# 16-head attention loops: softmax sums turned by transposes, inverted at 112x8, and spread by eight narrow products

**Profile.** The page is one execution under the profiler, slowest core; times in us unless marked ns, Lnnn a source line. Parts: engine busy times, 40 slices in busy tenths (PEclk is TensorE's granted clock), DMA queues, the critical chain, the costliest instruction groups (busy, mean ns, idle before and its releaser), DMA issues. The chain is left out here.

```text
span 3750.7 us, 96944 instructions
## 1 busy us (share of the span) xinstructions
PE 3321.1 (89%) x40742; PEld 2446.1 (65%) x40742; DVE 2533.2 (68%) x3627; ACT 2094.4 (56%) x3894; POOL 1151.3 (31%) x1140
## 2 busy tenths in 40 slices
PE   7876999999998569999999994689999999999989
PEld 5664777777777556777777762456666666666655
DVE  5844677777764347777777746577878787878751
ACT  4511566665654124666665644467776767676733
POOL 0034221221220442221221200155454545555530
PEclk9977999999999788999999996799999999999989
DMA  7735556655652335545545510100000000000000
GB/s 200 207 93 160 155 155 165 167 150 159 172 142 45 97 109 137 134 121 125 138 118 123 138 33 0 32 25 17 25 17 25 17 26 23 20 25 17 17 17 10
DMA packets 134105, 333.74 MB, mean 89 GB/s; under 512 B 56259, under 2 KB 78347, under 8 KB 133675
## 3 DMA queue, kind: packets, MB, share of 16 engines
q1 hardware_dynamic: 130539, 321.11, 32.5%
q0 software_dynamic: 3136, 6.46, 0.5%
HBM read 162.39 MB, written 17.17 MB: 48 GB/s over the span
## 5 line engine op out<-in xcount | busy, mean ns | idle before, releaser
L2150 POOL TENSOR_TENSOR l_S<-l_S,l_shift 125x448 f32<-125x448 f32 (+1 forms) x416 | 461.4, 1147 | 329.2 <-ACT l_shift L2382 326.7
L1466 ACT ACTIVATE L1a_probs<-ps 125x448 f32<-125x448 f32 x768 | 383.7, 544 | 203.5 <-PE ps L1366 190.1
L1466 ACT ACTIVATE L2a_probs<-ps 125x448 f32<-125x448 f32 x768 | 383.1, 544 | 203.8 <-PE ps L1366 190.5
L1499 DVE TENSOR_REDUCE L2a_chunk_max<-ps 112x1 f32<-112x1000 f32 x256 | 301.1, 1196 | 150.3 <-PE ps L1325 149.9
L1499 DVE TENSOR_REDUCE L1a_chunk_max<-ps 112x1 f32<-112x1000 f32 x256 | 300.9, 1196 | 136.6 <-PE ps L1325 136.1
L2363 ACT ACTIVATE ctx_stats<-ps 125x512 f32<-125x512 f32 (+1 forms) x416 | 248.3, 597 | 180.0 <-PE ps L2208 170.8
L2260 PE MATMUL ps<-l_S,l_z 125*128 125x448 f32 x768 | 344.1, 545 | 0.0
L2427 DVE TENSOR_REDUCE l_norms<-ctx_stats 125x8 f32<-125x512 f32 (+1 forms) x416 | 268.3, 676 | 77.7 <-ACT ctx_stats L2363 77.7
L2453 DVE SCALAR_TENSOR_TENSOR l_S<-ps,l_neg_cols,l_inv_norms 125x448 f32<-125x448 f32 x384 | 256.3, 680 | 81.4 <-PE ps L2229 76.8
L1325 PE MATMUL ps<-L1a_keys,L1a_queries 98*112 98x500 f32 x768 | 264.8, 427 | 46.8 <-DVE L1a_chunk_max L1499 20.7
L1325 PE MATMUL ps<-L2a_keys,L2a_queries 96*112 96x500 f32 x768 | 264.4, 427 | 47.0 <-DVE L2a_chunk_max L1499 20.3
(11 more groups left out here) (494 smaller groups left out, 7100.9 us busy)
## 6 DMA issues: line engine op xcount, KB each, us to landing
L1a_keys<-L1a_k_hi SPq DMA_DIRECT2D x256, 187.5 KB
L2a_keys<-L2a_k_hi SPq DMA_DIRECT2D x256, 187.5 KB
L1a_ctx_T<-in_ctx_T SPq DMA_DIRECT2D x32, 750.0 KB, 6.2
xn<-L_valid SPq DMA_DIRECT2D x32, 750.0 KB, 7.7
L1a_keys<-L1a_k_lo SPq DMA_DIRECT2D x128, 187.5 KB
L2a_ctx_T<-in_ctx_T SPq DMA_DIRECT2D x32, 750.0 KB, 6.4
L2a_keys<-L2a_k_lo SPq DMA_DIRECT2D x128, 187.5 KB
a_ctx_N<-in_ctx_N SPq DMA_DIRECT2D x32, 672.0 KB
```

Source lines behind the costliest of these rows:

```text
L1466: nc.scalar.activation(probs[t % NPR][:, h * HQ // 2:(h + 1) * HQ // 2], s.ps[0:KP, i % 3, 0:HQ // 2], ACT.Exp).then_inc(probs_made, 1)
L1499: ins = nc.vector.tensor_reduce(chunk_max[:, n, 0:1], product, AX.XY, ALU.max)
L2150: nc.gpsimd.tensor_tensor(S[b % 2][0:r, t, :], S[b % 2][0:r, t, :], shift[0:r, :], ALU.add)\
```

**Starting point.**

| | before |
|---|---|
| time, median of 3 runs | 3732.46 us |
| span of the profiled execution | 3750.7 us |
| TensorE busy | 3321.1 us (89%) |
| VectorE busy | 2533.2 us (68%) |
| ScalarE busy | 2094.4 us (56%) |
| GpSimd busy | 1151.3 us (31%) |
| reciprocal of the sums (L1527) | 32 per layer, median 1548 ns |
| multiplication by the inverses (L1529) | 32 per layer, median 392 to 393 ns |

**Task.**

```python
# L1 (masked, with biases) and L2 (neither), for each of the 32 batches
scores = jnp.einsum('bhqd,bhkd->bhqk', qh, kh) / jnp.sqrt(jnp.float32(D_K))
attn = jax.nn.softmax(scores, axis=-1)          # exp(scores - max) / sum over the 1500 keys
out = jnp.einsum('bhqk,bhkd->bhqd', attn, vh)
...
return out @ Wo.T + bo
```

**Modification.** The item "sums" of step 5 becomes two transposes of acc (112 columns each), which put the sums of four heads into columns 8, 40, 72 and 104 of each 128; VectorE inverts these 112x8 values into inv. A new item "spread" of step 7 makes eight products of 112 columns: the weights are one column of inv repeated 32 times, the moving side is the 112x112 identity. VectorE then multiplies acc by the spread inverses out of PSUM. The loop has one scratch item more per batch; sum_rows and the semaphore normed go.

```diff
--- before.py
+++ after.py
@@ -1026,6 +1026,7 @@
     step_items[1].append(("values", 1, 0))
     step_items[3].append(("values", 1, 1))
     step_items[5].append(("sums", -1, 0))
+    step_items[7].append(("spread", -1, 0))
     step_items[10].append(("keys", 3, 0))
     step_items[11] += [("turn", 1, 0), ("keys", 3, 1)]
 
@@ -1041,7 +1042,7 @@
         scratch += of_batch(b, before_scores)
         for t in range(KT):
             scratch += of_batch(b, step_items[t])
-    scratch += [("sums", B - 1, 0)]
+    scratch += [("sums", B - 1, 0), ("spread", B - 1, 0)]
     place = {item: k for k, item in enumerate(scratch)}
     made = {item: k + 1 for k, item in enumerate(scratch)}
     by_dve, by_act = {}, {}
@@ -1085,7 +1086,6 @@
         wq, wk, wv = sb("wq", [D, D]), sb("wk", [D, D]), sb("wv", [D, D])
         bias_q, bias_k = sb("bias_q", [D, 1]), sb("bias_k", [D, 1])
         head_mask, group_mask = sb("head_mask", [D, H16]), sb("group_mask", [D, HPG])
-        sum_rows = sb("sum_rows", [D, 4, 32])
         q_dram = nc.dram_tensor(f"{layer}_q", [3, D, TOK], F32, kind="Internal").ap()
         valid = s.xn
         if masked:
@@ -1103,7 +1103,7 @@
         max_col = sb("max_col", [RW, RT])
         max_hi, max_lo = sb("max_hi", [RT, 2, RW], F32R), sb("max_lo", [RT, 2, RW], F32R)
         probs = [sb(f"probs{n}", [KP, HQ]) for n in range(NPR)]
-        acc, inv = sb("acc", [D, 4 * SQ]), sb("inv", [D, 4 * SQ])
+        acc, inv = sb("acc", [D, 4 * SQ]), sb("inv", [RW, 2, 4])
 
         q, q_hi, q_lo = heads_out[:, 0, :], heads_out[:, 1, :].bitcast(F32R), heads_out[:, 2, :].bitcast(F32R)
         if masked:
@@ -1117,8 +1117,7 @@
         neg_moved = [sem(f"neg_moved{n}") for n in range(NKB)]
         k_hi_made, k_lo_made, queries_made, max_made, hi_split, row_moved, scores_made = (
             sem(n) for n in ("k_hi_made", "k_lo_made", "queries_made", "max_made", "hi_split", "row_moved", "scores_made"))
-        probs_made, probs_used, acc_taken, normed = (
-            sem(n) for n in ("probs_made", "probs_used", "acc_taken", "normed"))
+        probs_made, probs_used, acc_taken = (sem(n) for n in ("probs_made", "probs_used", "acc_taken"))
         weights_loaded, mask_loaded, quads_loaded, zeroed, cut, prep, q_product, q_made, q_split = (
             sem(n) for n in ("weights_loaded", "mask_loaded", "quads_loaded", "zeroed", "cut", "prep", "q_product",
                              "q_made", "q_split"))
@@ -1283,7 +1282,7 @@
                 pool.wait_ge(queries_made, b * G + G)
 
             pool.wait_ge(ones_set, NQ + 4)
-            pool.wait_ge(prep, 3)
+            pool.wait_ge(prep, 2)
             for b in range(B):
                 for n in range(2):
                     take_keys_lo(b, n)
@@ -1333,14 +1332,25 @@
                 pe.wait_ge(max_made, b + 1)
                 nc.tensor.transpose(s.ps[0:RT, bank(item), 0:RW], max_col[:, :], s.ident[0:RW, 0:RW]).then_inc(products, 1)
 
-            def spread_sums(item):
+            def turn_sums(item):
                 kind, b, n = item
                 wait_for_banks(pe, item)
-                if b == 0:
-                    pe.wait_ge(prep, 3)
                 pe.wait_ge(acc_taken, b + 1)
-                nc.tensor.matmul(s.ps[:, bank(item), 0:4 * SQ], sum_rows[:, :, :].rearrange("p j i -> p (j i)"),
-                                 acc[:, :], start=True, stop=True).then_inc(products, 1)
+                for half in range(2):
+                    mm = nc.tensor.transpose(s.ps[0:RW, bank(item), half * D:(half + 1) * D],
+                                             acc[:, half * RW:(half + 1) * RW], s.ident[:, :])
+                mm.then_inc(products, 1)
+
+            def spread_inverses(item):
+                kind, b, n = item
+                wait_for_banks(pe, item)
+                pe.wait_ge(scratch_dve, by_dve[("sums", b, 0)])
+                for n in range(2 * 4):
+                    half, j = n // 4, n % 4
+                    mm = nc.tensor.matmul(s.ps[32 * j:32 * j + 32, bank(item), half * RW:(half + 1) * RW],
+                                          inv[:, half, j:j + 1].broadcast_to([RW, 32]), s.ident[0:RW, 0:RW], start=True,
+                                          stop=True, skip_group_check=True)
+                mm.then_inc(products, 1)
 
             def make(item):
                 if item[0] == "keys":
@@ -1351,8 +1361,10 @@
                     score_rows(item)
                 elif item[0] == "turn":
                     turn(item)
+                elif item[0] == "sums":
+                    turn_sums(item)
                 else:
-                    spread_sums(item)
+                    spread_inverses(item)
 
             def scores(b, t, h):
                 i = (b * KT + t) * 2 + h
@@ -1410,7 +1422,8 @@
                         make(item)
             for n in range(KT - GT, KT):
                 values(B - 1, n)
-            spread_sums(("sums", B - 1, 0))
+            turn_sums(("sums", B - 1, 0))
+            spread_inverses(("spread", B - 1, 0))
 
         @block.scalar
         def _(act):
@@ -1442,7 +1455,7 @@
             def take_acc(b):
                 act.wait_ge(probs_used, b * KT + KT)
                 if b:
-                    act.wait_ge(normed, b)
+                    act.wait_ge(scratch_dve, by_dve[("spread", b - 1, 0)])
                 nc.scalar.activation(acc[:, :], s.ps[:, 3, 0:4 * SQ], ACT.Copy).then_inc(acc_taken, 1)
 
             if masked:
@@ -1519,15 +1532,22 @@
                 nc.vector.tensor_tensor(max_lo[:, b % 2, :], turned, max_hi[:, b % 2, :].bitcast(F32), ALU.subtract)\
                     .then_inc(scratch_dve, 1)
 
+            def invert(item):
+                kind, b, n = item
+                dve.wait_ge(products, made[item])
+                if b:
+                    dve.wait_ge(products, made[("spread", b - 1, 0)])
+                turned = s.ps[0:RW, bank(item), 0:2 * D].rearrange("p (h c) -> p h c", h=2)
+                nc.vector.reciprocal(inv[:, :, :], turned[:, :, DK:D:32]).then_inc(scratch_dve, 1)
+
             def norm(item):
                 kind, b, n = item
                 dve.wait_ge(products, made[item])
                 if b == 0:
                     dve.wait_ge(terms_stored, 96)
-                nc.vector.reciprocal(inv[:, :], s.ps[:, bank(item), 0:4 * SQ]).then_inc(scratch_dve, 1)
-                dve.wait_ge(scratch_dve, by_dve[item])
                 nc.vector.tensor_tensor(heads_out[:, :, b * SQ:(b + 1) * SQ], acc[:, :].rearrange("p (c q) -> p c q", c=4),
-                                        inv[:, :].rearrange("p (c q) -> p c q", c=4), ALU.mult).then_inc(normed, 1)
+                                        s.ps[:, bank(item), 0:4 * SQ].rearrange("p (c q) -> p c q", c=4), ALU.mult)\
+                    .then_inc(scratch_dve, 1)
 
             def empty(item):
                 if item[0] == "keys":
@@ -1537,6 +1557,8 @@
                 elif item[0] == "turn":
                     split_maxima(item)
                 elif item[0] == "sums":
+                    invert(item)
+                elif item[0] == "spread":
                     norm(item)
 
             if masked:
@@ -1564,7 +1586,6 @@
             dve.wait_ge(cut, 2)
             nc.vector.tensor_reduce(group_mask[:, :], head_mask[:, :].rearrange("p (g h) -> p h g", h=HPG), AX.X,
                                     ALU.add).then_inc(prep, 1)
-            nc.vector.tensor_copy(sum_rows[:, :, :], bcast(s.ident[:, DK:D:32], 32, 2)).then_inc(prep, 1)
             for item in prologue:
                 empty(item)
             for b in range(B):
@@ -1573,7 +1594,8 @@
                 for t in range(KT):
                     for item in of_batch(b, step_items[t]):
                         empty(item)
-            norm(("sums", B - 1, 0))
+            invert(("sums", B - 1, 0))
+            norm(("spread", B - 1, 0))
 
             dve.wait_ge(quads_loaded, 16 * N_QUADS)
 
```

**Outcome.** About level: a run takes 0.41% less time than it did.

| | before | after |
|---|---|---|
| time, median of 7 runs | 3739.87 us | 3723.71 us |
| lowest to highest | 3731.1 to 3743.55 us | 3713.92 to 3740.61 us |
| ratio after / before, 95% interval | | 0.9959 [0.9945, 0.9974] |
| span of the profiled execution | 3750.7 us | 3719.7 us |
| reciprocal of the sums | 1548 ns | 198 ns |

The kernel became 0.41% faster, about 15 us (10 to 21 by the interval). The forecast started from 3732.46 us, the median of the first three runs; with four more the median is 3739.87 us. The two profiled executions differ by 31 us; part of that lies outside the loops that were changed. From the first to the last copy of acc, which are 31 batches apart in each loop, the time fell from 778.5 to 772.8 us in L1 and from 778.2 to 771.3 us in L2, 12.6 us together.

The account below looks back on a forecast made before the run. TensorE was taken to set the time in the loops. Spread 0.55 less wait 0.31 gave +0.24 us a batch, +15 us over 64 batches; less a few us for VectorE's freed time and shorter tails, 3743 us, range 3718 to 3770.

Parts of the forecast that it names:

- the right wait: Step 7: TensorE's row-maximum product waits for the reciprocal to free the sums' bank; the change ends this, 0.31 us a batch.
- the right new work: Step 7: the spread's eight products of 112 columns, two passes each, where no wait hides them; 0.55 us a batch.
- the wider weights: Spread in step 7: they raise its cost from 0.46 us to an estimated 0.55 us a batch.
- way to the other side: Whole kernel: old product's saving counts fully, narrow products overlap, freed VectorE removes 0.3 us of waits; 3720 us; faster 0.29.
- The old product of the sums and the transposes: TensorE: product of 0.56 us a batch goes, two transposes come; the difference mostly vanishes in the 0.48 us wait behind.
- VectorE's freed time: Whole kernel: with the shorter tails, it takes a few us off the forecast time.

**Why the prediction was wrong.**

The forecast was 3743 us: a sum of +0.24 us a batch or +15 us over 64 batches, less a few us, from a start of 3732.46 us, with 0.46 for slower. The kernel took 3723.71 us against 3739.87 us, 0.41% less. The forecast had the right wait and the right new work, but both sizes were wrong, and both errors made the change look worse than it was.

**The main cause.** The softmax sums and the row maxima share two pairs of PSUM banks. Before, VectorE inverted 128x224 sums straight out of the bank for 1.55 us, and TensorE's row product two steps later (step 7 of the 12 steps of a batch) stood still until the bank was free. The change needs 0.20 us for 112x8 sums, so the bank is free long before. This is worth 0.58 us a batch in step 7. With only a 0.38 us copy put ahead of the old inversion, so that the bank was free early and VectorE had more to do, step 7 fell from 2.73 to 2.15 us and the kernel took 3727.75 us, ratio 0.9967 [0.9955, 0.9978].

**The step that failed first: the wait was sized at 0.31 us, and was worth 0.58 us.** The 0.31 us is TensorE's idle time printed on the row product, 9.3 us in 30 batches. From the row product of step 6 to the first product by the values it was 2.31 us and became 1.73 us. The idle time misses two parts of that. Matmuls overlap, and their ends in the profile are modelled: without the wait the row product starts 0.17 us before the printed end of the scores ahead of it, and that overlap is lost with the wait. And from its start to the products by the values it took 0.85 us with the wait and 0.76 us without. Together, 0.32 + 0.17 + 0.09 = 0.58 us. The weight loads' own idle time before the same product, 14.6 us in 29 waits or 0.50 us each, was in the trace before and nearer to it. The Trainium skill, "Perfetto Trace Analysis", section "Summary: the profiler window per engine type", says that TensorE's window ends at an estimated end; printed ends that lie 0.17 us behind the next start are in line with that.

**The second: the spread was sized at 0.55 us, and costs 0.38 us.** From the first product by the values to the next scores it was 1.30 us and is 1.68 us, and with the eight products made twice step 7 grew by another 0.38 us. The forecast took 14.4 ns for a product of 56 columns, which is the busy time over the number of products. The busy time of such a burst of 96 runs to the modelled end of the last one, 1.37 us, while the last starts 1.16 us after the first: 12.2 ns each. Twice that for 112 columns is 24 ns, and 16 x 24 ns is the measured 0.38 us. So to scale by the columns was right, the price that was scaled was too high, and the 0.09 us added for the wider weights was not there: an fp32 pass cost 0.84 to 0.88 ns per moving column with 128 weight columns, and four passes in four column groups the same with 9 or 32. The Trainium skill, "TensorE: Matmul & The Clock Gate", section "LDWEIGHTS (loading the stationary operand)", puts a load at its columns over 1.2 in ns, which is 27 ns for 32 columns by estimate. The 32 loads of the doubled spread took 0.76 us, 24 ns each on average, but the single starts don't follow that rule: four loads start within 0.02 us, and the next four come 0.095 us after them, with their products.

With both sizes as measured the sum is -0.58 + 0.38 = -0.20 us a batch and -13 us over 64 batches, where the forecast had +0.24 and +15. The measured -15 us (10 to 21) agrees with this.

**Luck.** The forecast's way to the other side ended at 3720 us, near the measured 3723.71 us, but not by what happened: it kept the 0.31 us for the wait, had 0.46 us for the spread, and let the freed VectorE take 0.3 us from TensorE's waits for row reductions. Those waits did not fall; they rose from 18.5 to 23.3 us over the same stretch.

**What held.** The old product of the sums and the transposes don't count: they lie ahead of a wait for a row reduction that neither changes. Steps 5 and 6 took 3.11 us together before and after, and with the old product made twice the kernel took 3738.45 us, ratio 0.9997 [0.9986, 1.0009]. That there is one wait per batch to gain, and that the spread falls where nothing hides it, held too.

**VectorE's freed time** was given a few us. It doesn't shorten a step by itself, but it probably protects the gain: with the copy ahead of the old inversion, where VectorE kept the whole inversion, steps 8 and 9 gave 0.37 us of the 0.58 back. In the changed kernel those steps stayed at 1.11 and 0.89 us, and the spread took 0.38 us instead. So the two ways end almost equal, at ratios of 0.9959 and 0.9967, with intervals that overlap.

**Open.** Between the two loops (from the last copy of acc in L1 to the first in L2) the three profiled kernels with the old product of the sums took 268.4 us (as it was), 265.1 us (with the copy) and 265.5 us (with the product twice), and the two with the spread 259.2 and 257.9 us. That is 6 to 10 us in a stretch whose feed-forward work is the same in all five. It rests on one profile of each, its cause was not sought, and part of the measured 15 us may come from there. With the spread doubled the kernel took 3756.99 us, 33 us more than with it single, while the medians of the steps explain 24. In the profiled execution of that kernel some of the rest is single pauses of TensorE with no releaser. The DMA queue that brings instructions moved 323 packets before, 331 after and 339 with the spread doubled; whether the longer program has to do with the pauses was not tried.

**What to carry to other kernels.**

A wait of TensorE is priced by the starts of its instructions, against a stretch with the same work and no wait, and not by the idle time printed on one row: here 0.32 us of idle time stood for 0.58 us. A product is priced the same way, by the time from start to start and not by busy time over count: here 12.2 ns and not 14.4. When a slow VectorE operation reads PSUM, ask first when it gives the bank back: a 0.38 us copy ahead of a 1.55 us reciprocal gained nearly as much as making the reciprocal eight times cheaper. Work put ahead of a wait that stays is free up to that wait (0.38 us of product vanished in 0.48), and work one step later, where no wait follows, is paid in full (0.38 us for the spread, and 0.38 us again when it was made twice).

**What the runs showed of the hardware.**

The reciprocal took 1548 ns for 224 columns and 198 ns for 8, so (1548 - 198) / 216 = 6.25 ns a column above a small fixed part (on 128 and 112 partitions), while copy and multiplication of the same 224 columns took 380 and 392 ns. Reading it from SBUF instead of PSUM made almost no difference (1553 against 1548 ns). At a granted clock of 0.99 a pass of fp32 cost 0.84 to 0.88 ns per moving column: 0.420 us for 500 columns, 0.195 us for 224, 0.112 us for 128. Narrow passes into four column groups started 6 ns apart, and four of them took as long as one wide pass of their columns: 0.049 us for 56 columns, 0.095 us for 112. A single pass of 112 columns at 0.85 ns would be 0.095 us by estimate, and the 16 passes of the spread 1.52 us one after the other; the spread took 0.38 us, a quarter, so the four column groups ran side by side. The Trainium skill, "TensorEngine Tiling (Array Packing)", section "Theoretical Speedup", gives up to 4 times for 32 columns, and this agrees.
